# Inner square layers of a feed-forward block formed by halves, with seven products in place of eight

**Profiler page.** The page is one execution under the profiler, slowest core; times in us unless marked ns, Lnnn a source line. Parts: engine busy times, 40 slices in busy tenths (PEclk is TensorE's granted clock), DMA queues, the critical chain, the costliest instruction groups (busy, mean ns, idle before and its releaser), DMA issues.

```text
span 1982.9 us, 38303 instructions
## 1 busy us (share of the span) xinstructions
PE 1919.1 (97%) x14432; PEld 1222.8 (62%) x14432; DVE 1100.1 (55%) x2972; ACT 690.2 (35%) x1722; POOL 685.2 (35%) x712
## 2 busy tenths in 40 slices
PE   7799999999999999999999999999999999999999
PEld 4477777777776666665446666666645555555555
DVE  6788888888766676777666666666610010100100
ACT  4144344444445555552002455555521111111110
POOL 5543444344216666663000466666600000000000
PEclk9899999999999999999999999999999999999999
DMA  5211221121121010100000000000040000000000
GB/s 180 31 26 27 30 25 24 27 24 23 22 93 51 25 35 25 35 22 10 0 0 1 19 19 28 20 20 28 2 170 0 10 1 0 10 0 0 10 0 10
DMA packets 126070, 53.72 MB, mean 27 GB/s; under 512 B 108744, under 2 KB 117824, under 8 KB 125120
## 3 DMA queue, kind: packets, MB, share of 16 engines
q1 hardware_dynamic: 125888, 51.27, 10.4%
HBM read 45.38 MB, written 5.85 MB: 26 GB/s over the span
## 4 chain that ended last, share of the span: by engine, by line
PE 80%; DVE 11%; issue 5%; POOL 1%; ACT 1%; DMA 1%; SPq 1%; DVEq 0%; ACTq 0%; POOLq 0%
PE ps L2384 19%; PE ps L538 7%; PE ps L1484 5%; PE ps L2352 5%; PE ps L2028 4%; PE ps L1506 4%; PE ps L1540 4%; PE ps L1522 3%; PE ps L1561 3%; PE ps L604 3%; PE ps L2390 3%; PE ps L670 2%; PE ps L1627 2%; PE ps L1493 1%; DVE big_b L885 1%
## 5 line engine op out<-in xcount | busy, mean ns | idle before, releaser
L1943 POOL TENSOR_TENSOR h_w<-h_w 125x336 int32<-125x336 int32 x384 | 337.9, 909 | 219.7 <-ACT h_w L1726 219.6
L1830 DVE CUSTOM_DVE_ANT_0 h_w<-ps,h_w 112x375 f32<-112x375 f32 x512 | 263.2, 543 | 0.5 <-PE ps L1484 0.2
L885 DVE SCALAR_TENSOR_TENSOR big_b<-ps,taps,big_b 128x444 f32<-128x444 f32 (+2 forms) x288 | 194.0, 673 | 21.1 <-ACT big_b L780 6.5
L1726 ACT ACTIVATE h_w<-ps 125x336 f32<-125x336 f32 x512 | 197.9, 468 | 21.6 <-PE ps L1506 21.6
L2384 PE MATMUL ps<-big_b,h_w 128*128 128x448 f32 x512 | 193.1, 539 | 0.0
L2384 PE MATMUL ps<-big_a,h_w 128*128 128x448 f32 x512 | 193.1, 539 | 0.0
L251 POOL TENSOR_TENSOR rstd<-var_eps,minus_half 112x4 f32<-112x4 f32 x12 | 12.2, 1013 | 457.5 <-DVE var_eps L238 457.5
L2457 DVE TENSOR_TENSOR xn<-ps,w_s 112x512 f32<-112x512 f32 x8 | 5.5, 691 | 287.1 <-PE ps L2390 287.1
L2384 PEld LDWEIGHTS ps<-big_a,h_w 128*128 128x128 f32 x512 | 97.3, 190 | 95.1 <-issue 95.1
L2384 PEld LDWEIGHTS ps<-big_b,h_w 128*128 128x128 f32 x512 | 97.0, 190 | 94.0 <-issue 94.0
L1506 PEld LDWEIGHTS ps<-h_w 32*125 32x125 f32 x3072 | 96.0, 183 | 62.0 <-issue 61.2
(11 more groups left out here) (235 smaller groups left out, 3408.2 us busy)
## 6 DMA issues: line engine op xcount, KB each, us to landing
h_w<-in_h SPq DMA_DIRECT2D x2, 4096.0 KB, 17.2
kq_w<-in_ctxT SPq DMA_DIRECT2D x16, 375.0 KB, 3.4
h_w<-in_ctxT SPq DMA_DIRECT2D x16, 375.0 KB, 3.2
h_w<-in_mask SPq DMA_DIRECT2D x16, 164.1 KB, 3.7
kq_w<-in_kq_w SPq DMA_DIRECT2D x8, 256.0 KB, 3.5
w<-in_vz_w SPq DMA_DIRECT2D x8, 256.0 KB, 3.6
blocks<-h_w SPq DMA_DIRECT2D x128, 12.2 KB
expert_w<-in_expert_w SPq DMA_DIRECT2D x1, 2048.0 KB
```

The costliest lines, as they stand in the source:

```text
L885: dve.scalar_tensor_tensor(p3(dst)[:, :, i:], p3(ps[:, bank, 0:GT])[:, :, 0:T - i], k.taps[:, h, n, TAPS - 1 - i:TAPS - i], p3(dst)[:, :, ...
L1726: act.activation(k.PTx[(4 * Q + r) % RING], ps[0:CK, turned_bank(Q, r), 0:NC * T], ACT.Exp).then_inc(s["exp"], 1)
L1830: dve.tensor_tensor_reduce(k.masked[r % 2], ps[0:T, score_bank(Q, r), 0:S2], k.mask_add[n % 2], -1.0, 3.0e38, ALU.add, ALU.min, k.neg_max[ ...
L1943: pool.tensor_tensor(P.bitcast(I32), P.bitcast(I32), k.mask_I[n % 2], ALU.mult).then_inc(s["weights"], 1)
```

**Timings so far.**

| | us |
|---|---|
| median of three runs (1981.92 to 1984.33) | 1984.0 |
| the profiled execution, by its own time | 1984.19 |
| span of its trace | 1982.9 |
| TensorE busy in it | 1919.1 (97%) |
| VectorE busy in it | 1100.1 (55%) |
| ScalarE busy in it | 690.2 (35%) |
| GpSimd busy in it | 685.2 (35%) |

**Task.**

```python
def _L1_ffn_ref(x, w1_w, w1_s, w2_w, w2_s, h1_w, h1_s, h2_w, h2_s, w3_w, w3_s):
    D_IN, D_HID = (256, 1024)
...
    def _tlin(x, w, s):
        return jnp.einsum('bsi,oi->bso', x, w) * s
    h = jax.nn.silu(_tlin(x, w1_w, w1_s)) * _tlin(x, w2_w, w2_s)
    h = jax.nn.gelu(_tlin(h, h1_w, h1_s), approximate=False)
    h = jax.nn.gelu(_tlin(h, h2_w, h2_s), approximate=False)
    return _tlin(h, w3_w, w3_s)
...
x = x + _L1_ffn_ref(_layernorm(x, axis=-1), L1_ffn_w1_w, L1_ffn_w1_s, L1_ffn_w2_w, L1_ffn_w2_s, L1_ffn_h1_w, L1_ffn_h1_s, L1_ffn_h2_w, L1_ffn_h2_s, L1_ffn_w3_w, L1_ffn_w3_s)
```

**Patch.** In all square layers but the first of the first group, the 448 columns, the 1024 input channels and the 1024 output channels are each cut into two halves (NT = 224 columns, QT = 4 tiles). A layer was eight products of halves and is now seven products P1 to P7, each of 4 output tiles by 4 input tiles by 224 columns. Four sums of halves of the weights (S1 to S4, S1 in the place of a part of the weights) are made once for each of the two matrices: those of the second on VectorE, those of the first on GpSimd. Four sums of halves of the source (T1 to T4, T1 in place) are made for each layer on VectorE. ScalarE copies P1 out of PSUM, VectorE adds up the products to the four quarters of the output by seven adds for each output tile, and ScalarE runs gelu on each quarter in place. The first square layer of the first group stays as it was. The new buffers take room of tensors that are no longer read, and one new tensor.

In the parts not shown, `soft` has 128 partitions instead of 112 and is read at its first 112, and three semaphores are merged into others.

```diff
+QT = HT // 2
+NT = GT // 2
...
-    k.soft = sb("soft", [T, G, T])
+    k.soft = sb("soft", [128, G, T])
+    mixed = sb("mixed", [128, GT])
...
+    flat_kq = kq_w[:, :, :].rearrange("p a b -> p (a b)")
+    silu = k.silu[:, :, :].rearrange("p a b -> p (a b)")
+    free = (cut(flat_kq[:, HID // 2:], 2, NT) + [row[:, 0:NT] for row in k.xb_row] + cut(k.soft[:, :, :].rearrange("p a b -> p (a b)"), 2, NT)
+            + cut(mixed[:, :], 2, NT) + cut(silu, 4, NT))
+    k.T2, k.T3, k.T4 = ([free[3 * i + n] for i in range(QT)] for n in range(3))
+    first = ([w[:, :, :].rearrange("p a b -> p (a b)") for l in range(2) for w in k.xw[l].values()]
+             + cut(k.attn_w[:, :, :].rearrange("p a b -> p (a b)"), 3, HID // 2) + [flat_kq[:, 0:HID // 2]])
+    second = (cut(k.expert_w[:, :, :].rearrange("p a b -> p (a b)"), 8, HID // 2)
+              + cut(k.gdn_out_w[:, :, :].rearrange("p a b -> p (a b)"), 4, HID // 2))
+    k.S2, k.S3, k.S4 = [], [], []
+    for tiles in (first, second):
+        for n, kept in enumerate((k.S2, k.S3, k.S4)):
+            kept.append([tiles[3 * c + n] for c in range(QT)])
...
+FIRST_HALF, SECOND_HALF = slice(0, NT), slice(NT, GT)
+PRODUCTS = ((1, 0), (1, 1), (2, 0), (2, 1), (6, 0), (5, 0), (7, 0), (3, 0), (4, 0), (6, 1), (5, 1), (7, 1), (3, 1), (4, 1),
+            (1, 2), (6, 2), (5, 2), (7, 2), (2, 2), (3, 2), (4, 2), (1, 3), (6, 3), (5, 3), (7, 3), (2, 3), (3, 3), (4, 3))
+COMBINED = (("C11", 0), ("C11", 1), ("U", 0), ("R", 0), ("C22", 0), ("W", 0), ("C12", 0), ("C21", 0),
+            ("U", 1), ("R", 1), ("C22", 1), ("W", 1), ("C12", 1), ("C21", 1),
+            ("U", 2), ("R", 2), ("C22", 2), ("W", 2), ("C11", 2), ("C12", 2), ("C21", 2),
+            ("U", 3), ("R", 3), ("C22", 3), ("W", 3), ("C11", 3), ("C12", 3), ("C21", 3))
+GELUS = (("P1", 0), ("P1", 1), ("C11", 0), ("C11", 1), ("C22", 0), ("C12", 0), ("C21", 0), ("C22", 1), ("C12", 1), ("C21", 1),
+         ("P1", 2), ("C22", 2), ("C11", 2), ("C12", 2), ("C21", 2), ("P1", 3), ("C22", 3), ("C11", 3), ("C12", 3), ("C21", 3))
+def product_done(q, p, m):
+    return HT + len(PRODUCTS) * (q - 1) + PRODUCTS.index((p, m)) + 1
+def combined_done(q, part, m):
+    return len(COMBINED) * (q - 1) + COMBINED.index((part, m)) + 1
+def gelu_done(q, part, m):
+    return HT + len(GELUS) * (q - 1) + GELUS.index((part, m)) + 1
+def product_bank(p, m):
+    if p <= 2 and m == 1:
+        return (2, 5)[p - 1]
+    return {1: 0, 6: 1, 5: 2, 7: 3, 2: 4, 3: 5, 4: 1}[p]
+def first_product(k, q, m):
+    dst = (k.big_b, k.big_a)[q % 2]
+    return dst[:, QT + m, SECOND_HALF] if m < 2 else dst[:, m, FIRST_HALF]
+def weight_sums(eng, k, s, n):
+    w, ready = k.hw[n], s[f"hidden_w{n}"]
+    left, right = slice(0, HID // 2), slice(HID // 2, HID)
+    eng.wait_ge(ready, 16)
+    for c in range(QT):
+        eng.tensor_tensor(k.S3[n][c], w[:, c, left], w[:, c, right], ALU.subtract).then_inc(ready, 1)
+    for c in range(QT):
+        eng.wait_ge(ready, 16 + c + 1)
+        eng.tensor_tensor(k.S2[n][c], w[:, QT + c, right], k.S3[n][c], ALU.subtract).then_inc(ready, 1)
+    for c in range(QT):
+        eng.wait_ge(ready, 16 + QT + c + 1)
+        eng.tensor_tensor(k.S4[n][c], w[:, QT + c, left], k.S2[n][c], ALU.subtract).then_inc(ready, 1)
+    if n == 0:
+        eng.wait_ge(s["h12"], HT)
+    for c in range(QT):
+        eng.tensor_tensor(w[:, c, right], w[:, c, right], w[:, QT + c, right], ALU.add).then_inc(ready, 1)
+ALL_SUMS = 16 + 4 * QT
+def source_sums(dve, k, s, q, i):
+    src = (k.big_a, k.big_b)[q % 2]
+    at = 4 * QT * (q - 1) + 4 * i
+    if q % 2 == 0:
+        dve.wait_ge(s["h0"], nth(q // 2, HT, QT + i))
+    elif q == 1:
+        dve.wait_ge(s["gelu"], QT + i + 1)
+    else:
+        dve.wait_ge(s["gelu"], gelu_done(q - 1, "C21", i))
+    if q > 1 and i == 0:
+        dve.wait_ge(s["h12"], product_done(q - 1, 4, QT - 1))
+    dve.tensor_tensor(k.T3[i], src[:, QT + i, SECOND_HALF], src[:, i, SECOND_HALF], ALU.subtract).then_inc(s["mixed"], 1)
+    dve.wait_ge(s["mixed"], at + 1)
+    dve.tensor_tensor(k.T2[i], k.T3[i], src[:, i, FIRST_HALF], ALU.add).then_inc(s["mixed"], 1)
+    dve.tensor_tensor(src[:, i, SECOND_HALF], src[:, i, SECOND_HALF], src[:, i, FIRST_HALF], ALU.subtract).then_inc(s["mixed"], 1)
+    dve.wait_ge(s["mixed"], at + 2)
+    dve.tensor_tensor(k.T4[i], src[:, QT + i, FIRST_HALF], k.T2[i], ALU.subtract).then_inc(s["mixed"], 1)
 def ffn_pe(pe, k, s):
     ps = k.ps
-    layers = ((k.big_a, k.big_b), (k.big_b, k.big_a))
-
-    def source_is(n, g, tiles):
-
-        if n == 0:
-            pe.wait_ge(s["h0"], HT * g + tiles)
-        else:
-            pe.wait_ge(s["gelu"], HT * (2 * g + n - 1) + tiles)
-
-    def hidden(n, src, m, cs):
+    def hidden(m, cs):
         for c in cs:
-            ins = pe.matmul(ps[:, m % 4, 0:GT], k.hw[n][:, c, m * 128:(m + 1) * 128], src[:, c, :],
+            ins = pe.matmul(ps[:, m % 4, 0:GT], k.hw[0][:, c, m * 128:(m + 1) * 128], k.big_a[:, c, :],
                             start=(c == 0), stop=(c == HT - 1))
         return ins
+    def whole_layer():
+        pe.wait_ge(s["hidden_w0"], 16)
+        pe.wait_ge(s["h0"], HT - 1)
+        for m in range(2):
+            hidden(m, range(HT - 1))
+        pe.wait_ge(s["h0"], HT)
+        for m in range(2):
+            hidden(m, (HT - 1,)).then_inc(s["h12"], 1)
+        for m in range(2, HT):
+            if m >= 4:
+                pe.wait_ge(s["gelu"], m - 3)
+            hidden(m, range(HT)).then_inc(s["h12"], 1)
+    def product(q, p, m):
+        n = q % 2
+        src, w = (k.big_a, k.big_b)[n], k.hw[n]
+        at, far = slice(m * 128, (m + 1) * 128), slice((QT + m) * 128, (QT + m + 1) * 128)
+        for c in range(QT):
+            lhsT, rhs = {1: (w[:, c, at], src[:, c, FIRST_HALF]), 2: (w[:, QT + c, at], src[:, QT + c, FIRST_HALF]),
+                         3: (k.S4[n][c][:, at], src[:, QT + c, SECOND_HALF]), 4: (w[:, QT + c, far], k.T4[c]),
+                         5: (w[:, c, far], src[:, c, SECOND_HALF]), 6: (k.S2[n][c][:, at], k.T2[c]),
+                         7: (k.S3[n][c][:, at], k.T3[c])}[p]
+            ins = pe.matmul(ps[:, product_bank(p, m), FIRST_HALF], lhsT, rhs, start=(c == 0), stop=(c == QT - 1))
+        ins.then_inc(s["h12"], 1)
+    def summed(q, part, m):
+        pe.wait_ge(s["combined"], combined_done(q, part, m))
+    def tile_after_first(q, m):
+        if m:
+            summed(q, "C21", m - 1)
+        product(q, 6, m)
+        if m:
+            summed(q, "R", m - 1)
+        else:
+            pe.wait_ge(s["gelu"], gelu_done(q, "P1", 1))
+        product(q, 5, m)
+        if m:
+            summed(q, "W", m - 1)
+        product(q, 7, m)
+    def tile_end(q, m):
+        if m:
+            summed(q, "C12", m - 1)
+        else:
+            summed(q, "C11", 1)
+        product(q, 3, m)
+        summed(q, "U", m)
+        product(q, 4, m)
+    def layer_by_halves(q):
+        g, n = q // 2, q % 2
+        if n == 0:
+            pe.wait_ge(s["h0"], HT * (g + 1) - 1)
+        elif q == 1:
+            pe.wait_ge(s["gelu"], HT - 1)
+        else:
+            pe.wait_ge(s["gelu"], gelu_done(q - 1, "C11", QT - 1))
+        product(q, 1, 0)
+        product(q, 1, 1)
+        if n and g < NG - 1:
+            if g == 0:
+                pe.wait_ge(s["c_x"], 2 * B)
+            ln_pe(pe, k, s, LN_FFN + g + 1, 6)
+        if n == 0:
+            pe.wait_ge(s["h0"], HT * (g + 1))
+        elif q == 1:
+            pe.wait_ge(s["gelu"], HT)
+        else:
+            pe.wait_ge(s["gelu"], gelu_done(q - 1, "C21", QT - 1))
+        product(q, 2, 0)
+        product(q, 2, 1)
+        pe.wait_ge(s[f"hidden_w{n}"], ALL_SUMS)
+        pe.wait_ge(s["mixed"], 4 * QT * q)
+        for m in (0, 1):
+            tile_after_first(q, m)
+            tile_end(q, m)
+        for m in (2, 3):
+            pe.wait_ge(s["gelu"], gelu_done(q, "P1", m - 2 if m == 2 else 2))
+            product(q, 1, m)
+            tile_after_first(q, m)
+            summed(q, "C11", m - 2 if m == 2 else 2)
+            product(q, 2, m)
+            tile_end(q, m)
     def result(j, cs):
         for c in cs:
@@ -2391,66 +2585,148 @@
                             k.w3[:, c, :], start=(c == 0), stop=(c == HT - 1))
         return ins
+    ready = [c for c in range(HT) if c % QT < QT - 1]
     for g in range(NG):
         if g:
             pe.wait_ge(s["lnT_dve"], LN_FFN + KD * g + KD)
         for m in range(0 if g else BEGUN_FFN, HT):
             ffn_pe_gate(pe, k, s, g, m)
-        for n, (src, _) in enumerate(layers):
-            pe.wait_ge(s[f"hidden_w{n}"], 16)
-            source_is(n, g, HT - 1)
-            for m in range(2):
-                hidden(n, src, m, range(HT - 1))
-            source_is(n, g, HT)
-            for m in range(2):
-                hidden(n, src, m, (HT - 1,)).then_inc(s["h12"], 1)
-            for m in range(2, HT):
-                if m >= 4:
-                    pe.wait_ge(s["gelu"], nth(g, 2 * HT, n * HT + m - 4))
```

(165 more changed lines are left out.)

**After the run.** Faster: a run takes 1.8% less time than it did.

The changed kernel takes 1947.64 us as the median of 4 runs (1946.94 to 1948.58), against 1984.16 us before (now the median of four runs, where the table of before had three of them). The ratio is 0.9818 with a 95% interval of 0.9801 to 0.9835: faster by 1.8%, or 36.5 us by the medians. The profiled execution has a span of 1945.7 us.

What follows compares the result with a forecast made beforehand. The prediction took TensorE to bound the block: 1984.0 us before, less 40.3 for the products saved, plus 4.6 for bank waits and 1.5 for source sums, gave about 1950 us, with a range of 1944 to 1959.

Steps and rivals of the forecast that it cites:

- What the other engines add to the path: In the changed layers: 4.6 us of TensorE waits for a VectorE add, and about 1.5 us for source sums.
- TensorE bounds the block, and the pace of a 224-column instruction carries the sum: Feed-forward block: TensorE's chain holds no other engine; 224 columns take 189 ns, a new layer of 224 instructions 42.4 us.
- The rival, that such instructions take 225 ns: New layers: 224-column instructions with new weights miss their pace; 353 us against 337, about 2006 us in all; slower: chance 0.03.
- The weight load stays hidden: New layers on TensorE: a load lasts 190 ns, but loads overlap, as 112-column matmuls at 132 ns each show.
- Seven products for eight give back 40.3 us: Seven square layers on TensorE: each takes 5.8 us less than before, 40.3 us in all.
- One wait a layer on the PSUM bank that P4 and the next output tile's P6 share: Once a layer TensorE waits for a VectorE add of 0.39 us; gap 0.65 us with draining and restarting, 4.6 us in all.
- The 16 source sums before a group's second layer outlast P1 and P2: VectorE's sums take about 6.8 us, TensorE's P1 and P2 cover 6.1 us; about 1.5 us shows in all.
- All the other sums and copies lie off the path: Per layer: 28 VectorE adds 11 us, ScalarE under 13 us; weight sums about 11 us under the first layer's 48.

**Why the prediction was right.**

The prediction was 1950 us in a range of 1944 to 1959; the time is 1947.64 us, from 1984.16 us before. What the other engines add to the path was wrong in both of its terms, and the two errors cancelled, which was luck.

**TensorE bounds the block, and the pace of a 224-column instruction carries the sum: right.** The forecast was 189 ns, drawn between 216 ns at 256 columns and 376 ns at 448. Measured without gaps it is 189.2 ns when the products of the kernel before are cut into instructions of 224 columns and nothing else is changed, and 84.89/448 = 189.5 ns in the changed kernel without its bank wait. The rival, that such instructions take 225 ns and the kernel gets slower, is ruled out. The Trainium skill, page "TensorE: Matmul & The Clock Gate", section "Back-to-back issue gap", gives the gap of an isolated matmul at full clock as N/2.4 + 2.5 ns; taking 448 for the N of 224 columns, as the 0.833 ns a column between 256 and 448 columns (two cycles at 2.4 GHz) suggests, that is an estimate of 189.2 ns, and the trace agrees. The same section has streams of large matmuls run faster than the formula (131 ns at N = 512); this stream keeps to the formula.

**The weight load stays hidden: right, though the profile after looks otherwise.** In a new layer the loads are busy 42.21 of 42.82 us, where they had been 24.32 of 48.12 us, and a load's 190 ns is just the pace. Yet with 192 of the 224 columns multiplied the instructions followed each other in 162.6 ns with loads of 190 ns: loads overlap each other, and columns set the pace. The Trainium skill, page "Perfetto Trace Analysis", section "Identifying the Most-Contended Engine", takes the busy share of weight loads, next to the share of peak FLOPs, as a measure of TensorE's headroom; here a share of 99% did not mean that loads were the limit.

**Seven products for eight give back 40.3 us: right.** With the one wait taken away the block is 530.8 - 490.8 = 40.0 us shorter than before. The product that is left out in each layer is the main cause of the outcome: with it put back and all the sums kept, the block grew by 42.3 us and the kernel took 1992.02 us, 0.4% slower than the kernel before. Instructions of 224 columns by themselves cost 0.3 us a layer.

**One wait a layer on the PSUM bank that P4 and the next output tile's P6 share, 0.65 us each with draining and restarting and 4.6 us in all: the mechanism was right, the size too small.** With P4 in a bank of its own the block is 5.7 us shorter, 0.82 us a layer: 0.54 us of waiting and 0.28 us of draining before it and restarting behind it.

**The 16 source sums before a group's second layer outlast P1 and P2 and show for about 1.5 us: wrong, they show for nothing.** The step that failed is the cost of an add: I took its length of 0.39 us, 6.8 us until the last sum, and it was 5.4 us. In a queue one add begins before the other has ended. The timeline of VectorE and TensorE at the start of the last layer (start us, us):

```profile
1884.79 0.39 DVE L2700 TENSOR_TENSOR big_b<-big_b,ps 128x224 f32<-128x224 f32 x1 [1.12 <-PE ps L2517]
...
1888.49 0.39 DVE L2479 TENSOR_TENSOR big_b<-big_b 128x224 f32<-128x224 f32 x1
1888.79 0.38 DVE L2481 TENSOR_TENSOR silu<-big_b,mixed 128x224 f32<-128x224 f32 x1
1889.10 0.39 DVE L2476 TENSOR_TENSOR silu<-big_b 128x224 f32<-128x224 f32 x1
...
1890.13 0.38 DVE L2481 TENSOR_TENSOR silu<-big_b,silu 128x224 f32<-128x224 f32 x1
...
1890.66 0.62 PE L2517 MATMUL ps<-kq_w,expert_w 128*128 128x224 f32 x2
```

Starts are about 0.30 us apart where nothing is waited for, up to 0.42 us where an add waits for the one before it. The last sum ends at 1890.51 us, and P6 begins at 1890.66 us right behind P2. There is nothing to spare in this layer: with 12 more adds in these sums TensorE waited 2.7, 2.7 and 3.5 us at the start of three layers, and its next instruction began 0.14 us after the last sum; here it is 0.15 us.

**All the other sums and copies lie off the path: right.** VectorE is busy 12 to 16 us of a layer and ScalarE 9 to 10 us. The eighth product showed in full, 42.3 us for 7 x 32 instructions of 189 ns, so but for the bank wait nothing beside TensorE was a limit.

**The total.** The block went down by 34.3 us; the forecast was 40.3 - 4.6 - 1.5 = 34.2 us, and the runs have 40.0 - 5.7 - 0. The medians differ by 36.5 us, and the other 2.2 us lies ahead of the block. The block began at 1452.1 us in the trace before and at 1449.2 us in the one after, but with the changed feed-forward block taken out again and the rest of the change kept, the time was that of the kernel before (ratio 1.0001, 0.9991 to 1.001, so to within 2 us). Of the 2.9 us between the two traces, 1.3 us was there by 1431 us; the other 1.6 us came between there and the block, where TensorE's granted clock was 0.83 from 1430 to 1440 us in the trace before and 1.00 in the one after. Why the clock differed there, and what made the first 1.3 us, stays open.

**What to carry to other kernels.**

Where TensorE runs without a gap, its instruction count times its pace is the time, and fewer products are worth their price as long as the additions fit beside it: here 5.8 us gross a layer for some 15 us of VectorE. Take the pace of a new size from two sizes in the trace (busy time by count), never the mean length, for matmuls and for queued adds alike. Before such a change, look at which PSUM bank the next product needs while the last is still being read: one shared bank cost 0.82 us a layer, a seventh of the gross gain, and giving it its own took that off.

**What was unexpected of the hardware.**

VectorE was held up by GpSimd for 14 us, and this cost nothing only because nobody waited for its result. While GpSimd made its weight sums (12 adds of 512 columns, 1.27 us each, from 1465.26 us on), VectorE's four small operations of the next norm lasted 15.8 us, against 1.4 us before. The timeline of the changed kernel, then the groups of the kernel before at that place:

```profile
1465.33 15.78 DVE L265 TENSOR_SCALAR xn<-x,mean_var,rstd 112x256 f32<-112x256 f32 x4 [1.13 <-POOL rstd L272]
1481.03 1.88 DVE L2448 TENSOR_TENSOR expert_w<-h_w 128x512 f32<-128x512 f32 x3
```

```profile
L244 DVE TENSOR_SCALAR xn<-x,mean_var,rstd 112x256 f32<-112x256 f32 x4 | 1.4, 408 | 1.1 <-POOL rstd L251 1.1
```

The longest of these operations lasted 14.81 us where the median is 0.41 us. Later, four more such sums on GpSimd (1509.67 us, 5.40 us) met four source sums on VectorE, which lasted 0.90 to 1.46 us instead of 0.39 us:

```profile
1510.29 0.90 DVE L2476 TENSOR_TENSOR silu<-big_b 128x224 f32<-128x224 f32 x1 [4.59 <-ACT big_b L2616]
1511.22 1.34 DVE L2478 TENSOR_TENSOR silu<-silu,big_b 128x224 f32<-128x224 f32 x1
```

They ended at about 1515.3 us, a microsecond before P6 needed them. The Trainium skill, page "SBUF — State Buffer", section "SBUF: two separate sides", says that VectorE and GpSimd share a pair of ports by an exclusive lock held for a whole instruction, also by VectorE operations with two SBUF inputs against a GpSimd operation that reads SBUF. The second place agrees with it: these sums have two SBUF inputs, and GpSimd's operations last 1.27 to 1.42 us. At the first place the VectorE operation reads one tensor and two scalars for each partition, and it was held up not by one instruction of GpSimd but through all twelve; whether that is the same lock was not tested.

And a pause had a price beyond its length. With 12 more adds of VectorE in the source sums, TensorE waited 2.7 to 3.5 us at the start of three layers. Behind each wait it ran for a time at 375 ns an instruction, half its clock (1.2 of 2.4 GHz; granted clock 0.58 to 0.59 of full speed over the first 3.6 us behind each), and the next 40 instructions took 9.50 us in place of 7.57 us, 1.9 us for each wait. The waits of 0.54 us in the changed kernel did not bring the clock down: the granted clock was 1.00 over its layers.
